# Reordering VectorE's opening in a transformer block, with one weight split moved to GpSimd

## The chip, the core and the metric

The kernel runs on one core of one Trainium2 chip. TensorE does the matmuls; VectorE (DVE), ScalarE (ACT) and GpSimd (POOL) work on tiles beside it, each through its own list of instructions in order; SyncE (SP) issues the DMAs. The metric is device time in microseconds, the median of the runs; lower is better. Before the change it was 455.97 us (three runs, 453.62 to 456.94).

## What is computed

1024 tokens of 256 features go through a feed-forward stage, an attention stage and the feed-forward stage again, each added to the residual `x`. The change touches the first feed-forward stage alone:

```
x = x + 0.5 * ffn(layernorm(x), gate_w, expert_w, expert_b)
x = x + attention(layernorm(x), ...)
x = x + 0.5 * ffn(layernorm(x), gate_w, expert_w, expert_b)

def ffn(x, gate_w, expert_w, expert_b):
    gate_logits = x @ gate_w.T                       # 8 experts
    top_vals, top_idx = top_k(gate_logits, 2)
    w = softmax(top_vals)
    y_all = einsum('td,eod->teo', x, expert_w) + expert_b
    return sum over the two of w * y_all[top_idx]
```

## The kernel before

The tokens are 8 tiles of 128 rows, in two halves of four. The 8 experts are 4 chunks of two. The product of a tile t with a chunk c is a *pair* (t, c): a matrix of 128x512 in one of four PSUM banks (the Y ring). To keep precision, activations and weights are split into a high and a low part (`xhi`, `xlo`, `whi`, `wlo`), and a pair is six matmuls: hi*hi, hi*lo and lo*hi for two halves of the depth (`expert_pair`, L813; the matmuls are L824 to L826).

All experts are computed for all tokens. A *combine* (`combine_pair`, L1294, VectorE) then adds a pair's two experts into `x`, each scaled by the token's weight for it, which is zero where the expert wasn't chosen; it also frees the pair's bank. The weights come from the *routing* (`route`, L1252, VectorE): the gate's logits are copied from PSUM (L1259), the largest are found (L1263), the gap of the two is taken (L1265), ScalarE takes its exponential (`egap`, L620), VectorE meanwhile looks up the indices (L1267), casts them (L1269) and compares them with a list (L1273), and then makes the two weights (L1277 to L1281), `wts` (L1284) and `wstack` (L1291). TensorE transposes `wstack` in the *weights turn* (`weights_turn`, L856), ScalarE drains the result as `wT`, and from it the bias is made (`bias`), which VectorE adds (`add_bias`, L1312).

A half's layer norm has two parts on VectorE: `norm_stats` (L1223; statistics L1230, L1233, and L1235, which adds the epsilon to the variance) and `norm_apply` (L1237), with ScalarE's square root (`root`) between them. The normed tiles are transposed by TensorE (`xnT_turn`, L773, two banks a half), and ScalarE drains each bank and makes `xhi` (`split_drain`, L594). GpSimd makes `xlo` (`low_activations`, L447, L451). The transposes and the weights turn share a ring of two PSUM banks.

The weights of a chunk come by DMA (issue L369), ScalarE rounds them to `whi` (`high_weights`, L604), and the low part is the difference of the two: `low_weights` (L341, one operation of 128x1024, L345). For the first FFN, VectorE makes all four low parts.

Each engine's order is written out by hand. In the opening:

- TensorE (`first_ffn`, L833): the first half's transposes and gate, then chunk 0 for tiles 0 to 3, the weights turn of the first half, chunk 1 for tiles 0 to 3, the transposes of the second half, chunk 2, the second half's gate, bias, chunk 3, bias, then tile 4 with all its chunks, the second weights turn, and tiles 5 to 7.
- VectorE (L1320 on): the first half's norm, low part of chunk 0, the second half's norm, low part of chunk 1, routing of the first half, combines of chunk 0, low part of chunk 2, combines of chunk 1, low part of chunk 3, combines of chunk 2, bias, routing of the second half, combines of chunk 3, and so on.
- ScalarE (`ffn`, L608): drains of the first half with `whi` of chunk 0 between them, the second half's root, `whi` of chunks 1 to 3, the exponential, the drain of `wT`, drains of the second half.
- GpSimd (L455 on): the four `xlo`, then an identity in bf16 (L458) and masks.

SyncE waits for all four low parts before it loads the next weights into the same room (L376).

Of the kernel before, what the change touches and what calls it, by code (L numbers as in the profile page):

```python
# [17 lines left out]
CHUNKS = E // 2  # L18
# [74 lines left out]
FIRST = 4  # L93
# [35 lines left out]
def build(nc, a, out):  # L129
    ctx = ExitStack()  # L130
    with ctx:
# [11 lines left out]
        def sem(name):  # L143
            return ctx.enter_context(nc.semaphore(name))
# [132 lines left out]
        wexp_in = [sem(f"wexp_in{i}") for i in range(CHUNKS)]  # L277
# [38 lines left out]
        def t_use(key):  # L316
            if key in tr.at:
                return tr.use(key)
            i = len(T_ORDER) + T_TAIL.index(key)
            return TB[i % 2], t_full[i % 2], t_free[i % 2], i // 2  # L320
# [20 lines left out]
        def low_weights(engine, f, c, loaded):  # L341

            engine.wait_ge(loaded[c], 16)
            engine.wait_ge(whi_ready, CHUNKS * f + c + 1)
            engine.tensor_tensor(wlo[f][:, c, :, :], wraw[:, c, :, :], whi[:, c, :, :].bitcast(F32), ALU.subtract) \  # L345
                .then_inc(wlo_ready[c], 1)
# [83 lines left out]
        def _(pool):  # L430
# [21 lines left out]
                    .then_inc(xlo_ready, 1)  # L452


            for i in range(4):  # L455
                low_activations(0, i)
            pool.wait_ge(ident_made, 1)
            pool.tensor_copy(identb[:, :], ident[:, :]).then_inc(masks_made, 1)  # L458
# [117 lines left out]
        def _(act):  # L576
            def root(n, half):
                act.wait_ge(var_ready, 2 * n + half + 1)
                act.activation(sd[:, 4 * half:4 * half + 4], varE[:, 4 * half:4 * half + 4], ACT.Sqrt) \
                    .then_inc(sd_ready, 1)  # L580

            def drain(use, dst, src_of, scale=None):
                bank, full, free, prior = use
                act.wait_ge(full, prior + 1)
                if scale is None:
                    act.copy(dst, src_of(bank)).then_inc(free, 1)
                else:
                    act.activation(dst, src_of(bank), ACT.Copy, scale=scale).then_inc(free, 1)
# [15 lines left out]
            def high_weights(c, loaded):  # L604
                act.wait_ge(loaded[c], 16)
                act.copy(whi[:, c, :, :], wraw[:, c, :, :]).then_inc(whi_ready, 1)

            def ffn(f, n):  # L608

                for half in range(2):  # L610
                    split_drain(f, n, 2 * half)
                    if f == 0 and half == 0:
                        high_weights(0, wexp_in)
                    split_drain(f, n, 2 * half + 1)
                    if f == 0 and half == 0:
                        root(0, 1)
                        for c in range(1, CHUNKS):
                            high_weights(c, wexp_in)
                    act.wait_ge(gap_ready, 2 * f + half + 1)
                    act.activation(egap[:, 4 * half:4 * half + 4], gap[:, 4 * half:4 * half + 4], ACT.Exp) \  # L620
                        .then_inc(egap_ready, 1)
                    if f == 1 and half == 0:
                        root(2, 1)
                    drain(t_use(("wT", f, half)), wT[:, BANK * half:BANK * (half + 1)], lambda b: b[0:STACK, :])

            root(0, 0)
# [15 lines left out]
            for i in range(4):  # L642
                k, half = i // 2, i % 2
# [121 lines left out]
        def _(pe):  # L765
            def begin(use):

                bank, full, free, prior = use
                if not isinstance(prior, int) or prior > 0:
                    pe.wait_ge(free, prior)  # L770
                return bank

            def xnT_turn(n, half):  # L773
                for i in (2 * half, 2 * half + 1):
                    use = t_use(("xnT", n, i))
                    bank = begin(use)
                    pe.wait_ge(xn_ready, NT * n + 2 * i + 2)
                    for t in range(2):
                        for k in range(KD):
                            mm = pe.transpose(bank[:, k * 256 + t * P:k * 256 + (t + 1) * P],  # L780
                                              xn[:, 2 * i + t, k * P:(k + 1) * P], ident[:, :])
                    mm.then_inc(use[1], 1)
# [30 lines left out]
            def expert_pair(f, t, c):  # L813
                use = y_use(("y", f, t, c))
                bank = begin(use)
                if t == 0:
                    pe.wait_ge(whi_ready, CHUNKS * f + c + 1)
                    pe.wait_ge(wlo_ready[c], f + 1)
                if t % 2 == 0 and c == 0:
                    pe.wait_ge(xhi_ready, 4 * f + t // 2 + 1)  # L820
                    pe.wait_ge(xlo_ready, 4 * f + t // 2 + 1)
                cols = slice(t * P, (t + 1) * P)
                for k in range(KD):
                    pe.matmul(bank, xhi[:, k, cols], whi[:, c, k, :], start=(k == 0), stop=False)  # L824
                    pe.matmul(bank, xhi[:, k, cols], wlo[f][:, c, k, :], start=False, stop=False)  # L825
                    mm = pe.matmul(bank, xlo[:, k, cols], whi[:, c, k, :], start=False, stop=(k == KD - 1))  # L826
                mm.then_inc(use[1], 1)
# [5 lines left out]
            def first_ffn():  # L833

                for t in range(FIRST):
                    expert_pair(0, t, 0)
                weights_turn(0, 0)
                for t in range(FIRST):
                    expert_pair(0, t, 1)
                xnT_turn(0, 1)  # L840
                for t in range(FIRST):
                    expert_pair(0, t, 2)
                gate(0, 0, 1)
                bias(0, 0)
                for t in range(FIRST):
                    expert_pair(0, t, 3)
                bias(0, 1)
                experts(0, 4)
                weights_turn(0, 1)
                experts(0, 5)  # L850
                bias(0, 2)
                experts(0, 6)
                bias(0, 3)
                experts(0, 7)

            def weights_turn(f, half):  # L856
                use = t_use(("wT", f, half))
                bank = begin(use)
                pe.wait_ge(wstack_ready, 2 * f + half + 1)
                for tt in range(4):  # L860
                    mm = pe.transpose(bank[0:STACK, tt * P:(tt + 1) * P], wstack[:, 4 * half + tt, :].bitcast(F32), ident[:, :])
                mm.then_inc(use[1], 1)
# [53 lines left out]
            for i in range(4):  # L916
                use = yr.use(("absorb_k", i))
                bank = begin(use)
                k, half = i // 2, i % 2
# [290 lines left out]
        def _(dve):  # L1210
# [108 lines left out]

            norm_stats(0, 0)  # L1320
            norm_apply(0, 0)
            low_weights(dve, 0, 0, wexp_in)
            norm_stats(0, 1)
            norm_apply(0, 1)
            low_weights(dve, 0, 1, wexp_in)
            route(0, 0)
            for t in range(FIRST):
                combine_pair(0, t, 0)
            low_weights(dve, 0, 2, wexp_in)
            dve.wait_ge(bhi_ready, 1)  # L1330
# [260 lines left out]
```

## Time and profile before

| | |
|---|---|
| median of 3 runs | 455.97 us (453.62 to 456.94) |
| profiled execution | 456.7 us, its span 455.0 us |
| mean granted TensorE clock | 0.981 of full speed |
| busy, share of the span | PE 94%, DVE 70%, ACT 50%, POOL 45% |
| the first FFN | until about 66 us of the span |

The page gives each engine's busy time over the whole span. The list of waits says what an idle engine waited for; the chain is followed back from the last instruction, at each step to what released it; the timeline lists instructions by start time, with the idle time before them in brackets and what ended it. A row of the timeline with a count merges neighbours of one line. The starts of small operations on VectorE can overlap by a tenth of a microsecond.

### The profile page before, as it was taken

To read this page: it belongs to the slowest core of one execution; us is meant where nothing else is said; L and a number is where in the kernel's file an instruction comes from. 1 tells how busy PE (TensorE), PEld (TensorE's weight loads), DVE (VectorE), ACT (ScalarE), POOL (GpSimd) and SP (SyncE) were. 2 spreads that over 40 slices of the span, in tenths; PEclk is the share of its full clock that TensorE was granted. 3 is DMA by queue.
4 is the path that set the end of the run, shared out by engine and by line. 5 is a ranking of instruction groups with operands and counts; after the bars stand their busy time and mean duration, and the time that the engine had idled before them with its cause. 6 is when DMAs were issued, how large, how long until landed. Compare 5 with 4: busy or idle time off the path is not lost.

```text
span 455.0 us, 7842 instructions
## 1 busy us (share of the span) xinstructions
PE 426.0 (94%) x2668; PEld 331.8 (73%) x2668; DVE 319.4 (70%) x609; ACT 227.9 (50%) x478; POOL 205.2 (45%) x178
## 2 busy tenths in 40 slices
PE   7899999999979899999898998998999999999997
PEld 6688887478756677776676776776776788888885
DVE  4999996373737668659659757857677842689886
ACT  4420104685753766767767677668656523053000
POOL 2130015529373666676586576676672014322000
PEclk9899999997969999999999999999999999999999
DMA  8906002000070745854674584476457994000010
GB/s 276 434 32 173 1 23 95 1 1 0 1 194 15 188 106 125 208 139 103 173 180 105 131 208 116 118 182 157 119 139 188 288 236 100 0 2 0 24 46 25
DMA packets 18447, 52.90 MB, mean 116 GB/s; under 512 B 5488, under 2 KB 8056, under 8 KB 18040
## 3 DMA queue, kind: packets, MB, share of 16 engines
q1 hardware_dynamic: 18424, 52.60, 43.3%
q8 instruction: 13, 0.21, 0.2%
q14 instruction: 10, 0.08, 0.1%
HBM read 13.79 MB, written 1.05 MB: 33 GB/s over the span
## 4 chain that ended last, share of the span: by engine, by line
PE 56%; DVE 15%; SPq 12%; issue 5%; ACT 5%; DMA 4%; POOL 1%; DVEq 1%; ACTq 0%; POOLq 0%
SPq L398 12%; PE C L1113 8%; PE S L1176 6%; PE S L824 5%; PE S L826 5%; PE S L825 5%; DVE room L1457 4%; DMA room<-room 3%; DVE x L1299 3%; PE S L1080 3%; PE S L1082 3%; PE S L1081 3%; DVE negmax L1467 2%; ACT room L714 2%; PE S L922 2%
## 5 line engine op out<-in xcount | busy, mean ns | idle before, releaser
L714 ACT ACTIVATE room<-S,negmax 128x256 f32<-128x256 f32 (+7 forms) x128 | 94.7, 745 | 80.4 <-DVE negmax L1467 64.2
L1467 DVE TENSOR_REDUCE negmax<-S 128x1 f32<-128x1024 f32 (+3 forms) x64 | 64.5, 1009 | 64.6 <-PE S L1085 64.6
L1457 DVE STREAM_TRANSPOSE room<-room 128x768 f32<-128x768 f32 (+4 forms) x96 | 91.3, 960 | 0.0
L1113 PE MATMUL C<-room,values 128*64 128x128 f32 (+1 forms) x864 | 67.6, 311 | 0.0
L1299 DVE SCALAR_TENSOR_TENSOR x<-S,wts,x 128x256 f32<-128x256 f32 x128 | 61.9, 484 | 7.7 <-PE S L826 3.8
L491 POOL TENSOR_TENSOR qT<-qT,cos_room 64x512 f32<-64x512 f32 x30 | 38.4, 1280 | 62.9 <-ACT swapped L669 52.8
L1113 PEld LDWEIGHTS C<-room,values 128*64 128x64 f32 x864 | 51.7, 137 | 12.6 <-issue 0.7
L824 PE MATMUL S<-whi,xhi 128*128 128x512 f32 x128 | 52.2, 408 | 0.6 <-DVE x L1299 0.5
L825 PE MATMUL S<-wlo,xhi 128*128 128x512 f32 x128 | 51.2, 400 | 0.0
L826 PE MATMUL S<-whi,xlo 128*128 128x512 f32 x128 | 51.1, 399 | 0.0
L1080 PE MATMUL S<-k_hi,q_hi 128*128 128x512 f32 (+3 forms) x128 | 48.8, 382 | 1.4 <-POOL q_lo L549 1.0
L1082 PE MATMUL S<-k_hi,q_lo 128*128 128x512 f32 (+3 forms) x128 | 46.2, 361 | 0.0
L1081 PE MATMUL S<-k_lo,q_hi 128*128 128x512 f32 (+3 forms) x128 | 46.0, 360 | 0.0
L492 POOL TENSOR_TENSOR swapped<-swapped,sinT 64x512 f32<-64x512 f32 x30 | 38.5, 1283 | 0.0
L494 POOL TENSOR_TENSOR qT<-qT,swapped 64x512 f32<-64x512 f32 x28 | 35.9, 1281 | 2.2
L451 POOL TENSOR_TENSOR xlo<-cpT_room,xhi 128x512 fp32r<-128x512 f32 x8 | 10.3, 1304 | 46.7 <-ACT xhi L602 46.7
L521 POOL TENSOR_TENSOR rwide<-rsum,ones 128x512 f32<-128x512 f32 x16 | 16.7, 1041 | 32.6 <-DVE rsum L1441 32.0
L1080 PEld LDWEIGHTS S<-k_hi,q_hi 128*128 128x128 f32 x128 | 24.5, 192 | 7.9 <-issue 2.1
L1471 DVE TENSOR_REDUCE negmax<-S 128x2 f32<-128x256 f32 (+3 forms) x32 | 25.8, 808 | 5.5 <-PE S L1085 4.9
L1073 PE MATMUL S<-keysT,qT 128*128 128x128 f32 (+2 forms) x96 | 26.5, 400 | 2.9 <-ACT room L714 2.9
L824 PEld LDWEIGHTS S<-whi,xhi 128*128 128x128 f32 x128 | 24.4, 191 | 6.6 <-DVE x L1299 1.2
L826 PEld LDWEIGHTS S<-whi,xlo 128*128 128x128 f32 x128 | 24.5, 192 | 6.0
(194 smaller groups left out, 762.2 us busy)
## 6 DMA issues: line engine op xcount, KB each, us to landing
room<-room SPq DMA_DIRECT2D x256, 144.0 KB, 2.8
wq_room<-in_expert_w SPq DMA_DIRECT2D x8, 512.0 KB, 6.3
room<-in_W_qc SPq DMA_DIRECT2D x1, 2048.0 KB, 11.9
room<-in_W_o SPq DMA_DIRECT2D x1, 2048.0 KB, 17.7
x<-in_x SPq DMA_DIRECT2D x4, 256.0 KB, 3.3
wq_room<-in_W_qr SPq DMA_DIRECT2D x1, 1024.0 KB, 5.8
ctxT<-in_W_idx SPq DMA_DIRECT2D x1, 1024.0 KB, 4.7
out<-x SPq DMA_DIRECT2D x3, 256.0 KB, 2.1
```

Source lines behind the costliest of these rows:

```text
L398: sp.dma_start(dst[32 * s:32 * s + 32, b * SLOT:(b + 1) * SLOT], src[32 * b:32 * b + 32, s * SLOT:(s + 1) * SLOT]).then_inc(landed[j], 16)
L714: act.activation(slots(stage[j])[:, :, h, at:at + w, :].rearrange("p a k n -> p k a n"), S[u % 3][:, from_col:from_col + w * P].rearrange( ...
L824: pe.matmul(bank, xhi[:, k, cols], whi[:, c, k, :], start=(k == 0), stop=False)
L825: pe.matmul(bank, xhi[:, k, cols], wlo[f][:, c, k, :], start=False, stop=False)
L826: mm = pe.matmul(bank, xlo[:, k, cols], whi[:, c, k, :], start=False, stop=(k == KD - 1))
L1080: pe.matmul(s[:, c:c + n], hi, k_hi[:, c:c + n], start=True, stop=False)
L1081: pe.matmul(s[:, c:c + n], hi, k_lo[:, c:c + n], start=False, stop=False)
L1082: mm = pe.matmul(s[:, c:c + n], lo, k_hi[:, c:c + n], start=False, stop=(c + n < w))
L1113: mm = pe.matmul(cols[64 * h:64 * h + 64, t0:t0 + count, :], values[:, kt, :], blocks.rearrange("p a t n -> p t a n"), start=(kt == 0 and ...
L1299: ins = dve.scalar_tensor_tensor(out=x[:, t, :], in0=bank[:, e * O:(e + 1) * O], scalar=wts[:, t, 2 * c + e:2 * c + e + 1], in1=x[:, t, :] ...
L1457: dve.transpose(out=blocks, in_=blocks).then_inc(staged, 1)
L1467: dve.tensor_reduce(negmax[:, u % 3, h:h + 1], S[u % 3][:, 0:w], AX.X, ALU.max, negate=True).then_inc(negmax_ready, 1)
```

## The change

VectorE: the second half's statistics come ahead of the low part of chunk 0; the low part of chunk 1 is no longer VectorE's; the first routing and the combines of tiles 0 and 1 for chunk 0 come ahead of the second half's `norm_apply`, those of tiles 2 and 3 behind it. GpSimd makes the low part of chunk 1 between its second and third `xlo`. ScalarE makes `whi` of chunks 2 and 3 behind the exponential. TensorE does chunk 1 of tiles 0 to 3 ahead of the weights turn, which then stands directly ahead of the second half's transposes. Nothing else differs; the second FFN has its own order.

```diff
--- before.py
+++ after.py
@@ -452,7 +452,10 @@
                     .then_inc(xlo_ready, 1)
 
 
-            for i in range(4):
+            for i in range(2):
+                low_activations(0, i)
+            low_weights(pool, 0, 1, wexp_in)
+            for i in range(2, 4):
                 low_activations(0, i)
             pool.wait_ge(ident_made, 1)
             pool.tensor_copy(identb[:, :], ident[:, :]).then_inc(masks_made, 1)
@@ -614,13 +617,15 @@
                     split_drain(f, n, 2 * half + 1)
                     if f == 0 and half == 0:
                         root(0, 1)
-                        for c in range(1, CHUNKS):
-                            high_weights(c, wexp_in)
+                        high_weights(1, wexp_in)
                     act.wait_ge(gap_ready, 2 * f + half + 1)
                     act.activation(egap[:, 4 * half:4 * half + 4], gap[:, 4 * half:4 * half + 4], ACT.Exp) \
                         .then_inc(egap_ready, 1)
                     if f == 1 and half == 0:
                         root(2, 1)
+                    if f == 0 and half == 0:
+                        for c in range(2, CHUNKS):
+                            high_weights(c, wexp_in)
                     drain(t_use(("wT", f, half)), wT[:, BANK * half:BANK * (half + 1)], lambda b: b[0:STACK, :])
 
             root(0, 0)
@@ -834,9 +839,9 @@
 
                 for t in range(FIRST):
                     expert_pair(0, t, 0)
-                weights_turn(0, 0)
                 for t in range(FIRST):
                     expert_pair(0, t, 1)
+                weights_turn(0, 0)
                 xnT_turn(0, 1)
                 for t in range(FIRST):
                     expert_pair(0, t, 2)
@@ -1319,12 +1324,13 @@
 
             norm_stats(0, 0)
             norm_apply(0, 0)
+            norm_stats(0, 1)
             low_weights(dve, 0, 0, wexp_in)
-            norm_stats(0, 1)
+            route(0, 0)
+            for t in range(2):
+                combine_pair(0, t, 0)
             norm_apply(0, 1)
-            low_weights(dve, 0, 1, wexp_in)
-            route(0, 0)
-            for t in range(FIRST):
+            for t in range(2, FIRST):
                 combine_pair(0, t, 0)
             low_weights(dve, 0, 2, wexp_in)
             dve.wait_ge(bhi_ready, 1)
```

## Rows read from the trace of the kernel before

**Rows 1.** the page, busy time of the engines

```profile
PE 426.0 (94%) x2668; PEld 331.8 (73%) x2668; DVE 319.4 (70%) x609; ACT 227.9 (50%) x478; POOL 205.2 (45%) x178
```

**Rows 2.** what TensorE waited for, 0 to 67 us: total, times, longest us

```profile
PE S L861 <- DVE wstack L1291: 1.6, 1, 1.6
PE S L824 <- DVE x L1299: 0.5, 2, 0.3
```

**Rows 3.** chain that ended last, 0 to 67 us: start, us, what

```profile
11.82 1.33 DVE stats L1230 x4
20.73 0.41 DVE x L1299
24.80 1.23 DVE wlo L345
30.66 2.32 DVE wlo L345
42.21 0.50 PE S L824
42.70 0.23 PE S L825
```

**Rows 4.** stretches: us; PE, PEld, DVE, ACT, POOL busy (instructions); PEclk, DMA, GB/s

```profile
12.70:16.30 3.60, 3.60 (x10) 2.83 (x9) 3.12 (x16) 2.51 (x4) 0.28 (x1) 0.53 1.00 427
...
42.20:66.00 23.80, 23.76 (x106) 19.14 (x107) 22.31 (x54) 2.07 (x3) 0.00 (x0) 1.00 0.00 1
```

**Rows 5.** timeline of VectorE in the opening

```profile
10.45 1.38 DVE L345 TENSOR_TENSOR wlo<-wq_room,whi 128x1024 fp32r<-128x1024 f32 x1 [2.40 <-ACT whi L606]
14.03 0.18 DVE L1242 RECIPROCAL rs<-sd 128x4 f32<-128x4 f32 x1 [0.27 <-ACT sd L579]
17.28 0.19 DVE L1259 COPY logits<-M 128x32 f32<-128x32 f32 x1
17.90 0.17 DVE L1265 TENSOR_TENSOR gap<-top 128x4 f32<-128x4 f32 x1
18.66 0.17 DVE L1269 CAST topf<-topi 128x8 f32<-128x8 uint32 x1
19.08 0.16 DVE L1277 TENSOR_SCALAR w<-egap 128x4 f32<-128x4 f32 x1
```

**Rows 6.** timelines of ScalarE and of GpSimd in the opening

```profile
10.85 0.62 ACT L602 CAST xhi<-cpT_room 128x512 fp32r<-128x512 f32 x1
13.90 2.93 ACT L606 CAST whi<-wq_room 128x1024 fp32r<-128x1024 f32 x3
16.85 1.28 ACT L620 ACT_TABLE_LOAD   x1
...
9.47 1.27 POOL L451 TENSOR_TENSOR xlo<-cpT_room,xhi 128x512 fp32r<-128x512 f32 x1 [6.97 <-ACT xhi L602]
11.55 1.43 POOL L451 TENSOR_TENSOR xlo<-cpT_room,xhi 128x512 fp32r<-128x512 f32 x1 [0.80 <-ACT xhi L602]
29.35 2.55 POOL L451 TENSOR_TENSOR xlo<-cpT_room,xhi 128x512 fp32r<-128x512 f32 x2 [16.38 <-ACT xhi L602]
31.83 1.30 POOL L458 CAST identb<-ident 128x128 bf16<-128x128 f32 x1
```

**Rows 7.** timeline near the end: GpSimd's four L345, VectorE's L1235 beside the last

```profile
381.56 9.31 POOL L345 TENSOR_TENSOR wlo<-wq_room,whi 128x1024 fp32r<-128x1024 f32 x4 [11.20 <-DMA room<-room]
...
389.39 1.51 DVE L1235 TENSOR_SCALAR varE<-mv 128x4 f32<-128x4 f32 x1
```

**Rows 8.** DMA issues between 4.20 and 4.65 us: size, us to landing

```profile
wq_room<-in_expert_w SPq DMA_DIRECT2D x1, 512.0 KB, 6.0
```

**Rows 9.** timeline of TensorE: start, us, engine, line, what [idle before it]

```profile
18.89 0.40 PE L826 MATMUL S<-whi,xlo 128*128 128x512 f32 x1
27.40 1.04 PE L780 MATMUL S<-ident,room 128*128 128x128 f32 x8
28.19 0.48 PE L824 MATMUL S<-whi,xhi 128*128 128x512 f32 x1
```

## The prediction, made before the changed kernel ran

> **What bounds the kernel now.** I read four views in this order. The busy times first: TensorE is busy for 94% of the span, VectorE for 70% [rows 1], so what can be won on one stage is TensorE's idle time in it. Then TensorE's waits in the stretch that the change touches: 1.6 us for the routing (wstack, the input of the first weights turn), and twice, 0.5 us in all, for a combine that frees a Y bank [rows 2]. Then the chain that ended last: from 11.82 to 42.2 us it does not run over TensorE but over VectorE without a gap (second half's norm, L345, routing, combines, L345 of chunk 2 and 3, combines, second routing), and it passes to TensorE at 42.21, where the pair of tile 4, chunk 0 starts [rows 3]. So VectorE's list of work sets the opening twice: it makes TensorE idle at 19 to 21.7 us, and again at 42. From 42.2 to 66 us TensorE is busy for 23.76 of 23.80 us [rows 4], so whatever is won at 42.21 reaches the end of the first FFN, and what follows it is started by that end. The stage to price is therefore "when does pair (4, 0) start", now 42.21.
>
> **Part 1: the second half's statistics move ahead of L345.** VectorE idles 2.40 us before L345 of chunk 0 at 10.45 [rows 5], so from 8.05. The statistics took 1.94 us on the chain, from 11.82 [rows 3] to 0.27 us before the reciprocal at 14.03 [rows 5]; so they fit into the hole, and the 1.94 us and the 0.27 us for the root leave the chain. Not quite for nothing: their last operation, a small L1235, falls at about 9.8, while GpSimd's first xlo runs from 9.47 to 10.74 [rows 6]. The row for that pair of operations is at the end of the kernel: an L1235 issued at 389.39 beside GpSimd's last L345 takes 1.51 us and ends at 390.90, where the four L345 end at 390.87 [rows 7]. So I let L1235 end at 10.77. L345 of chunk 0 then runs 10.8 to 12.0 at 1.23 us [rows 3], against 11.83 now (10.45 + 1.38) [rows 5]. Cost 0.2 us for the first expert pair, whose other input (gate bank, whi) is there by then.
>
> **Part 2: chunk 1's low part goes to GpSimd.** It takes one L345 off VectorE, 1.23 us, and puts one on GpSimd: 9.31 us for four [rows 7], 2.33 us each. It waits for the second xlo (now 11.55 + 1.43 = 12.98 [rows 6]; about 13.2, because it starts when L345 of chunk 0 ends) and for ScalarE's whi of chunk 1: xhi ends at 11.47, the root follows without a wait, and one of the three casts (2.93 us) takes 0.98 [rows 6], so 12.7; the chunk itself lands 6.0 us after its issue, by 10.7 [rows 8]. GpSimd thus ends at about 15.6. TensorE wants it after chunk 0's 24 matmuls, now at 18.89 + 0.23 = 19.12 and then 0.2 later, so 3.7 us of cover. Queued behind the waiting instruction on GpSimd are the other two xlo, whose data come after 26 us, and the masks: nothing waits.
>
> **Part 3: the routing moves to 12.0 and meets that GpSimd operation.** Its first operations read PSUM or take one input. The subtraction L1265, 0.62 us into the routing (17.28 to 17.90) [rows 5], would be issued at 12.66, with xlo running until 13.2; I let it end at 13.25. Its price is covered, since ScalarE's Exp has to wait for the table load: 1.28 us [rows 6] behind the cast that ends at 12.7, so 13.95, then 0.2. The index searches take VectorE to 13.9. Then comes the cast L1269, and GpSimd's L345 stands from 13.25 to 15.6. Here I bound from both sides. If small operations slip past GpSimd, only Exp counts: egap at 14.15, and from L1277 to the first combine it is 20.73 - 19.08 = 1.65, so combines begin at 15.8. If L1269 is held as L1235 was, it ends at 15.65, and 20.73 - 18.83 = 1.90 later combines begin, at 17.55. If L1269 gets through but the tensor_scalar L1277, the same operation and shape as L1235, is held, it is 15.65 + 20.73 - 19.24 = 17.14. I take 17.55, nearest to the row that shows a small operation held to the end. The Trainium skill, page "SBUF — State Buffer", section "Who interferes with whom", says that VectorE operations in a two-port mode, and those with two inputs in SBUF while GpSimd reads SBUF, fully block behind GpSimd's instruction. By that rule the equality tests L1273, which stand between L1269 and L1277, are held whatever L1269 does, and the start is between 17.3 and 17.55. No row here shows a small two-input operation beside GpSimd, and the sum goes by the row of L1235.
>
> **Part 4: the norm of the second half stands between two combines.** From its first reciprocal at 14.03 to the routing at 17.28, less one L345 (1.2), it costs 2.1 us [rows 5]. A pair's combine is (24.80 - 20.73) / 4 = 1.02 us [rows 3]. So bank 0 comes free at 18.57, bank 1 at 19.6, bank 2 at 17.55 + 2.03 + 2.1 + 1.02 = 22.7, bank 3 at 23.7, and L345 of chunk 2 starts at 23.7, where it now starts at 24.80: VectorE is 1.1 us ahead.
>
> **Part 5: TensorE.** Chunk 0 ends at 19.3. Chunk 1, no longer behind the weights turn, starts at once; six matmuls at 0.23 [rows 3] are 1.39 us, so its tiles 0 and 1 end at 22.1, and tile 2 waits for its bank until 22.7, 0.6 us, and restarts with 0.50 in place of 0.23 [rows 3]. It ends at 22.75 + 0.27 + 2.78 = 25.8. Weights turn and xnT turn now follow each other: four and eight transposes, at 0.79 us for eight (27.40 to 28.19) [rows 9], so 1.2 us. The second xnT bank is the one that ScalarE drains wT from: a drain of that size is 0.6 us [rows 6], beside 0.4 us of transposes, so a new wait of about 0.25. Chunk 2 starts at 27.3, now 28.19 [rows 9]. From there to pair (4, 0) the list is unchanged: 42.21 - 28.19 less the 0.3 us wait [rows 2] is 13.7, so 41.0. VectorE frees its bank 1.1 us earlier than now, at 41.1. The later decides: pair (4, 0) starts at about 41.1.
>
> **Part 6: what costs nothing.** L345 of chunk 3 ran 2.32 us [rows 3], beside the two xlo and the identity's cast (29.35 to 33.1) [rows 6]. In the changed order xlo and L345 both come about 1.1 us earlier, so that collision stays. Chunks 2 and 3 of whi move behind Exp and end at about 16.1; their reader starts at 23.7, so 7.6 us of cover; behind them ScalarE has only the wT drain, at 26. SyncE's wait for all four low parts ends with chunk 3's, about 1.1 us earlier.
>
> **Sum.** 1.1 us. The profiled execution took 456.7 us, span 455.0; so 455.6 there. The median of the runs is 455.97, 0.7 below that execution; on it 454.9.
>
> **Rivals.** (A) *GpSimd holds nobody.* Combines begin at 15.8, TensorE never waits for bank 2 (free at 21.0, wanted at 22.1): chunk 1 ends at 24.9, chunk 2 starts at 26.3, pair (4, 0) at 40.1, gain 2.1: 453.8. For it: L1265 to L1284 touch 4 to 32 elements a partition. Against: L1235 has four [rows 7]. (B) *GpSimd's L345 goes ahead of L1265.* L1265 then ends at 15.65, combines begin 20.73 - 18.07 = 2.66 later, 18.3, and gain falls to 0.35: 455.6. For it: xlo and L345 stand directly behind each other. Against: the identity's cast, directly behind an xlo, took 1.30 us at 31.83 [rows 6] while VectorE's L345, issued at 30.66 [rows 3], ended at 32.98: the one that had waited longer went first. The same page and section of the Trainium skill says that issue order decides who blocks; by that VectorE goes first here too, which is why (B) is kept low. (C) *The other side: TensorE's clock.* Between 12.7 and 16.3 us the granted clock was 0.53, the lower level of 1.2 GHz, after an engine that had waited and turned tiles [rows 4]. If the new wait at 22 us brought such a stretch back, it costs (1 - 0.53) x 3.6 = 1.7 us on TensorE's side and decides from 1.1 us on: 455.97 - 1.1 + 1.7 = 456.6, slower. Against: the 1.6 us wait of now brought no such fall. (D) *The gain doesn't arrive*: something after 66 us that does not hang on the first FFN's end takes it back: 456.0. Nothing I saw in the waits names one.
>
> **How the numbers follow.** Forecast 0.52; A 0.20; B 0.13; C 0.07; D 0.08. The three runs before lie from 453.62 to 456.94, so a median carries over 1 us of its own; 1% (4.6 us) is about what a measurement of this kernel can tell from no change, and none of the cases reaches it. The cases lie from 453.8 to 456.6; with that scatter the range is 452.8 to 456.9. Faster by over 1%: 0.04, for A with scatter; within: 0.93; slower by over 1%: 0.03, for C with scatter.
>
> **What would show it.** The L1235 of the second half ends with the first xlo, near 10.8. GpSimd shows one L345 of about 2.3 us from 13.3. In the first routing one of L1269 to L1277 lasts 1.3 us or more, and ends with that L345; a normal 0.17 there speaks for A, a long L1265 for B. TensorE's 1.6 us wait on wstack is gone, a wait of about 0.6 us on x at 22 us stands in its place, a short one appears inside the xnT turn, and pair (4, 0) starts near 41.1. Wrong it would be if chunk 1 waited for wlo, or if the opening gained as said and the end did not.

## The result: 0.6% faster, more than forecast

After the change the median is 452.35 us (451.16 to 453.31, 7 runs); the kernel before, run beside it, has 455.15 (453.21 to 456.94, 7 runs). The ratio is 0.994 [0.9913, 0.9968], a gain of 2.8 us (1.5 to 4.0). Two repeats of the unchanged pair gave 0.9962 [0.9938, 0.9986] and 0.9935 [0.9906, 0.9963]. Over all runs whose clock is on record, 132 of before have a median of 454.65 and 26 of after 452.61: 2.0 us. The forecast was 454.9, 1.1 us below the 455.97 of the three runs known then, with 452.8 as its lower end; 452.35 lies below that.

The profiled execution of after took 453.31 us, with a span of 451.6 and a mean granted clock of 0.989; that of before had 456.7, 455.0 and 0.981. Lines below L460 of the old code stand three to five lower now (the first pair matmul is L829, `varE` L1240, the gap L1270, the cast L1274, the combine L1304). The busy times hardly move, against [rows 1]:

```profile
PE 422.7 (94%) x2668; PEld 329.8 (73%) x2668; DVE 319.9 (71%) x608; ACT 227.4 (50%) x478; POOL 207.3 (46%) x179
```

TensorE's waits from 0 to 67 us, against [rows 2]: wstack is gone, one wait for a combine's bank and one inside the transposes' ring have come.

```profile
PE S L829 <- DVE x L1304: 1.1, 1, 1.1
...
PE S L785 <- ACT wT L589: 0.2, 1, 0.2
```

VectorE's timeline in the opening (start us, us, what; in brackets the idle time before it and what ended it):

```profile
10.05 0.96 DVE L1240 TENSOR_SCALAR varE<-mv 128x4 f32<-128x4 f32 x1
11.17 1.22 DVE L345 TENSOR_TENSOR wlo<-wq_room,whi 128x1024 fp32r<-128x1024 f32 x1 [0.16 <-ACT whi L609]
...
13.64 2.27 DVE L1270 TENSOR_TENSOR gap<-top 128x4 f32<-128x4 f32 x1
...
18.50 2.04 DVE L1304 SCALAR_TENSOR_TENSOR x<-S,wts,x 128x256 f32<-128x256 f32 x4
...
24.76 1.22 DVE L345 TENSOR_TENSOR wlo<-wq_room,whi 128x1024 fp32r<-128x1024 f32 x1
...
30.62 2.08 DVE L345 TENSOR_TENSOR wlo<-wq_room,whi 128x1024 fp32r<-128x1024 f32 x1
```

GpSimd's timeline of the same execution, against [rows 6]:

```profile
9.71 1.27 POOL L451 TENSOR_TENSOR xlo<-cpT_room,xhi 128x512 fp32r<-128x512 f32 x1 [7.22 <-ACT xhi L605]
12.27 1.28 POOL L451 TENSOR_TENSOR xlo<-cpT_room,xhi 128x512 fp32r<-128x512 f32 x1 [1.29 <-ACT xhi L605]
13.51 2.39 POOL L345 TENSOR_TENSOR wlo<-wq_room,whi 128x1024 fp32r<-128x1024 f32 x1
```

And ScalarE's, where the first cast of weights waits for its chunk:

```profile
10.01 1.04 ACT L609 CAST whi<-wq_room 128x1024 fp32r<-128x1024 f32 x1 [0.38 <-DMA wq_room<-in_expert_w]
```

The small `varE` operation lasts 0.96 us, until the first xlo is done, and the gap of the routing, four elements a partition, 2.27 us, until GpSimd's L345 is done. That is rival B of the prediction, in this execution: the chunk's DMA landed late (0.38 us of waiting at ScalarE), so the routing came behind GpSimd and not ahead of it. The chain of after, against [rows 3]:

```profile
23.74 0.50 PE S L829
...
27.91 0.66 PE S L785 x4
...
42.01 0.42 PE S L829
```

From 23.74 us on the chain stays on TensorE but for one drain of ScalarE (`wT`, 27.28), where that of before stays on VectorE until 42.21. Pair (4, 0) starts at 41.93 by the timeline (the chain counts it from the end of the matmul ahead of it, 42.01), 0.3 us ahead of before. Yet the two spans differ by 3.4 us. Where the rest lies is seen in stretches of 100 to 140 us (columns as in [rows 4]; the granted clock is the third from the end). Of before:

```profile
100.00:118.00 18.00, 18.00 (x102) 14.94 (x102) 6.58 (x13) 11.81 (x29) 12.72 (x11) 0.81 0.00 1
126.00:138.00 12.00, 9.70 (x38) 6.31 (x39) 3.36 (x6) 7.19 (x14) 8.85 (x8) 0.72 0.81 197
```

Of after:

```profile
100.00:118.00 18.00, 18.00 (x101) 14.97 (x101) 6.62 (x12) 11.52 (x28) 12.68 (x11) 0.81 0.00 1
126.00:138.00 12.00, 10.01 (x51) 6.13 (x50) 5.02 (x9) 6.97 (x14) 10.54 (x10) 1.00 0.79 197
```

Both have a stretch near 110 us in which TensorE was granted less than 2.4 GHz. Before has a second one from 126 to 138 us, and after has none: (1 - 0.72) x 12 = 3.4 us of clock. Nothing in the diff touches that place. I call such a stretch at the lower level (1.2 GHz) a low stretch. This pair of profiles says little about the change, since the two executions differ in a place that it doesn't touch.

### The profile page after: what moved, and what is told of

It is laid out like the page before. It is cut to its first block, busy times and chain, and to the rows that moved or that the text cites. A ratio compares the mean times of both kernels' runs of the same rounds, so it can differ in the third digit from the quotient of the medians.

```text
span 451.6 us, 7842 instructions
## 1 busy us (share of the span) xinstructions
PE 422.7 (94%) x2668; PEld 329.8 (73%) x2668; DVE 319.9 (71%) x608; ACT 227.4 (50%) x478; POOL 207.3 (46%) x179
## 3 DMA queue, kind: packets, MB, share of 16 engines
HBM read 13.79 MB, written 1.05 MB: 33 GB/s over the span
## 4 chain that ended last, share of the span: by engine, by line
PE 61%; DVE 11%; SPq 10%; issue 5%; ACT 5%; DMA 4%; POOL 1%; DVEq 1%; ACTq 0%; POOLq 0%
SPq L398 10%; PE C L1118 9%; PE S L829 6%; PE S L1181 6%; PE S L831 6%; PE S L830 6%; DVE room L1463 4%; PE S L1085 3%; DMA room<-room 3%; DVE negmax L1473 3%; PE S L1087 3%; PE S L1086 3%; ACT room L719 2%; PE S L927 2%; PE S L952 2%
## 5 line engine op out<-in xcount | busy, mean ns | idle before, releaser
L1304 DVE SCALAR_TENSOR_TENSOR x<-S,wts,x 128x256 f32<-128x256 f32 x128 | 61.9, 483 | 7.7 <-PE S L831 3.6
L829 PE MATMUL S<-whi,xhi 128*128 128x512 f32 x128 | 52.1, 407 | 1.1 <-DVE x L1304 1.1
L829 PEld LDWEIGHTS S<-whi,xhi 128*128 128x128 f32 x128 | 24.4, 191 | 7.1 <-DVE x L1304 1.7
```

Of the source, the lines that this page charges most:

```text
L1304: ins = dve.scalar_tensor_tensor(out=x[:, t, :], in0=bank[:, e * O:(e + 1) * O], scalar=wts[:, t, 2 * c + e:2 * c + e + 1], in1=x[:, t, :] ...
```

## The experiments

Two theories stood after the result. *Opening*: the change wins 1 to 2 us before 66 us, and the rest is which executions were drawn. *Clock*: the change also makes the low stretches of the clock rarer, by moving what comes after it, or by the waits that it takes away. The label is that of the expectation; ratios are to runs of before taken beside it.

### The unchanged kernels again

> The kernel before, unchanged, to see whether its runs are of one kind. Theory 1 (the missing 1.7 us of the gain is TensorE's clock behind the opening: the stretch at the lower level near 128 to 136 us that the profile of before has and that of after has not): the runs fall in two groups, mean granted clock near 0.981 with 455 to 457 us and near 0.989 with 453 to 454. Theory 2 (the gain is all made in the opening, and the two profiles happen to show a late opening after the change): all runs have one clock, near 0.981, and the times scatter without groups.

> The changed kernel, unchanged. The runs of before fall in two groups by their mean granted clock: 26 of 47 at 0.987 and over (median 453.4) and 21 at 0.985 and under (median 455.9); the seven runs of after were all at 0.989 or over. Theory 1 (after the change the low stretch near 128 us comes in fewer executions): at most 3 of 12 runs at 0.985 and under, median 452.4. Rival (chance: the share is as before): 4 to 7 of 12 at 0.985 and under, and a median near 453.5. At 0.987 and over both expect 452.3, 1.1 under before, which is the gain of the opening alone.

> The changed kernel once more, for the share of its runs at 0.985 and under, which is 3 of 19 so far against 49 of 117 of the kernel before and 7 of 24 with 1.1 us of matmuls behind the first FFN. Theory 1 (the change lowers the share): 0 to 3 of 12, median 452.5. Rival (chance): 4 to 7 of 12, median 453.3 or more.

before_again: 455.59 us (452.74 to 457.72, 12 runs), ratio 1.0013 [0.9982, 1.0044]. after_again: 452.71 (451.5 to 454.87, 12 runs). after_third: 452.68 (451.44 to 453.1, 7 runs). The mean granted clock of a run takes few values, and the time goes with it. All runs of the two unchanged kernels whose clock is on record:

| mean granted clock | before: runs, median us | after: runs, median us |
|---|---|---|
| up to 0.982 | 47, 456.28 | 1, 454.87 |
| 0.984 to 0.985 | 9, 455.72 | 3, 453.51 |
| 0.987 to 0.989 | 76, 453.31 | 16, 452.61 |
| 0.991 and more | none | 6, 451.48 |

The spread of before is thus mostly the clock's, and the three runs known at the time of the prediction (455.97) lay 1.3 us above the median of 132. After the change the clock is higher: 4 of 26 runs at 0.985 and under, where before has 56 of 132. Row by row the gain is 1.4, 2.2 and 0.7 us, the first two from one and three runs of after. So the mean clock doesn't part the gain into an opening and a clock: low stretches at different places give the same mean.

In after_third the opening goes as the forecast had it. VectorE:

```profile
10.01 0.95 DVE L1240 TENSOR_SCALAR varE<-mv 128x4 f32<-128x4 f32 x1
...
12.80 0.45 DVE L1270 TENSOR_TENSOR gap<-top 128x4 f32<-128x4 f32 x1
...
13.84 1.77 DVE L1274 CAST topf<-topi 128x8 f32<-128x8 uint32 x1
...
17.43 2.04 DVE L1304 SCALAR_TENSOR_TENSOR x<-S,wts,x 128x256 f32<-128x256 f32 x4
...
23.69 1.23 DVE L345 TENSOR_TENSOR wlo<-wq_room,whi 128x1024 fp32r<-128x1024 f32 x1
```

GpSimd:

```profile
13.19 2.39 POOL L345 TENSOR_TENSOR wlo<-wq_room,whi 128x1024 fp32r<-128x1024 f32 x1
```

The gap ends at 13.25, the cast L1274 is held to 15.61, the combines start at 17.43, L345 of chunk 2 at 23.69, and pair (4, 0) at 40.86. The nine profiled executions that have this routing beside this L345 (eight of kernels with the whole new opening, and turn_order_undone below) split: five go this way and four hold the gap. In the four ScalarE had waited for the chunk's DMA for 0.38 to 1.41 us, in the five for 0.29 at most.

### The opening, part by part

What one opening is worth is read from the first pair to pair (4, 0), which takes out most of when the chunk's DMA landed. It is 30.28 us in before, 29.11 in after, 28.67 in after_third. TensorE in after_third:

```profile
12.19 0.76 PE L829 MATMUL S<-whi,xhi 128*128 128x512 f32 x1
...
40.86 0.50 PE L829 MATMUL S<-whi,xhi 128*128 128x512 f32 x1
```

The same is read at the last matmul of the first FFN, where a gain has to be to be kept.

**stats_hoist_undone**: after, with the statistics back behind L345.

```diff
             norm_apply(0, 0)
-            norm_stats(0, 1)
             low_weights(dve, 0, 0, wexp_in)
+            norm_stats(0, 1)
             route(0, 0)
```

> The changed kernel with the second half's statistics behind the low part of chunk 0 again. Theory (the statistics in VectorE's hole are the main part): the root and so whi of chunk 1 come 2 us later, GpSimd's low part runs later and holds the routing longer, the first combine starts near 19.4 in place of 17.4, and from the first pair to pair (4,0) it takes 30.5 to 30.9 us, as much as before the change (30.28). Rival (the hoist saves little): 29.2 or less.

One profile: 29.93 us from the first pair to pair (4, 0), combines from 19.25. With all else of the change in place the hoist is thus worth 1.2 us against the mean of the new opening (28.74, below); the time expected without it, 30.5 to 30.9, was too long. In VectorE's timeline the hold stays and only takes another victim, the two-input equality tests:

```profile
15.20 0.17 DVE L1274 CAST topf<-topi 128x8 f32<-128x8 uint32 x1
15.40 2.36 DVE L1278 TENSOR_TENSOR hot<-iota,topf 128x32 f32<-128x32 f32 x2
```

**turn_order_undone**: after, with TensorE's weights turn ahead of chunk 1 again.

```diff
+                weights_turn(0, 0)
                 for t in range(FIRST):
                     expert_pair(0, t, 1)
-                weights_turn(0, 0)
                 xnT_turn(0, 1)
```

> The changed kernel with TensorE's order of before: the weights turn ahead of chunk 1. After the change wstack is there near 17.3 us, ahead of the end of chunk 0 near 19.4, and bank 2 is what chunk 1 waits for. Theory (VectorE's list decides, not TensorE's order): from the first pair to pair (4,0) it takes 28.4 to 28.7 us, as in the changed kernel (28.67 in its third profile), and the wait on wT goes. Rival (TensorE's new order is a part of the gain): 29.1 us or more and a wait on wstack of 0.4 or more.

28.68 us from the first pair to pair (4, 0): in this one profile TensorE's new order is worth nothing. There is no wait on wstack either: it is the earlier routing that takes it away.

**low1_on_vector**: after, with chunk 1's low part on VectorE, behind the first two combines.

```diff
-            low_weights(pool, 0, 1, wexp_in)
...
                 combine_pair(0, t, 0)
+            low_weights(dve, 0, 1, wexp_in)
             norm_apply(0, 1)
```

> The changed kernel with the low part of chunk 1 on VectorE again, behind the first two combines; GpSimd has none. Theory of the shared access: the first routing has no operation over 0.6 us and the first combine starts near 16.4, 2.1 us earlier than in the changed kernel; L345 then costs 1.2 of that, so pair (4,0) starts 0.5 to 0.9 us earlier than in the changed kernel, and at equal clock the time is 451.5 to 451.9: GpSimd's help is worth less than nothing as it is placed. Rival (GpSimd's part is what makes the gain): pair (4,0) starts 1.2 us later than in the changed kernel, time 453.5 at equal clock.

452.45 us (450.81 to 455.89, 12 runs), ratio 0.9963 [0.9931, 0.9994]: by the median no different from after. Nothing is held (gap 0.26, cast 0.17), combines start at 16.22, and VectorE's own L345 takes most of the time back; 28.42 us to pair (4, 0), 0.25 less than in after_third where 0.5 to 0.9 was expected. The 1.23 us that GpSimd takes off VectorE are thus paid for by what it holds.

**pool_waits_route**: after, with GpSimd's L345 kept back until the routing is done.

```diff
                 low_activations(0, i)
+            pool.wait_ge(wstack_ready, 1)
             low_weights(pool, 0, 1, wexp_in)
```

> The changed kernel, with GpSimd's low part of chunk 1 held until the first routing is done. Theory of the shared access (GpSimd's operation holds VectorE's small operations in the routing): L1270 of the first routing falls from 2.27 to under 0.6 us, the first combine starts near 16.4 in place of 18.5, TensorE's 1.1 us wait on x near 22 us goes, pair (4,0) starts 1.2 to 1.5 us earlier than in the changed kernel, near 40.5, and the time is near 451. Rival (VectorE is held by something else, or chunk 1 then waits for its low part): L1270 stays long, or a wait on wlo of 1 us or more appears, and the time stays at 452.4 or rises.

451.56 us (450.24 to 453.89, 12 runs), ratio 0.993 [0.9902, 0.9959]. VectorE:

```profile
12.96 0.33 DVE L1271 TENSOR_TENSOR gap<-top 128x4 f32<-128x4 f32 x1
...
13.88 0.17 DVE L1275 CAST topf<-topi 128x8 f32<-128x8 uint32 x1
...
16.00 2.04 DVE L1305 SCALAR_TENSOR_TENSOR x<-S,wts,x 128x256 f32<-128x256 f32 x4
...
22.43 1.23 DVE L345 TENSOR_TENSOR wlo<-wq_room,whi 128x1024 fp32r<-128x1024 f32 x1
```

GpSimd:

```profile
16.16 2.44 POOL L345 TENSOR_TENSOR wlo<-wq_room,whi 128x1024 fp32r<-128x1024 f32 x1 [2.89 <-DVE wstack L1297]
```

Without the hold the combines start 1.43 us earlier than in after_third; from the first pair to pair (4, 0) it is 28.04 us, 0.63 less, and to the last matmul of the first FFN 51.14, 0.96 less. The 2.44 us of L345 now lie beside the combines, which read one input from PSUM and still take 0.51 each. Its median is 1.05 us below that of the 26 runs of after. Measured side by side, the same step (pool_waits_fill against after_fill_ahead, below) is 0.94 us, in six runs each that overlap.

### A shift of what comes after

Both kernels, with matmuls that nobody reads, about 1 and 3 us of them, at the end of the first FFN: if the clock's later stretches hung on the moment at which attention starts, a delay would bring them back.

```diff
             first_ffn()
+            use = c_use(("bias", 0, 3))
+            pe.wait_ge(use[2], use[3] + 1)
+            for _ in range(N):
+                pe.matmul(C[:, 0:P], ident[:, :], ident[:, :], start=True, stop=True)
```

N is 5 in after_plus_1us, after_plus_1us_again and before_plus_1us, and 13 in after_plus_delay and before_plus_delay.

> The changed kernel with 13 more matmuls of the identity behind the first FFN, about 1.4 us of TensorE alone. Theory 1 (whether the low clock comes near 128 us depends on when the work arrives there): not 1.4 us more but either that, near 453.8 at the same clock of 0.989, or near 456.5 with a clock of 0.981 or less. Theory 2: 453.8 and the clock unchanged.

> The kernel before with the same 13 matmuls behind the first FFN. Theory 1: the time does not rise by 1.4 us; where the low stretch near 128 us goes with the shift, it stays at 454 to 455 with a clock of 0.988, though work was added. Theory 2: 455.15 + 1.4 = 456.6, clock 0.981.

> The changed kernel with 5 matmuls of the identity behind the first FFN: 13 took 2.89 us, so 1.1 us, which brings all that follows back to where it stood before the change. Theory of the shift (the share hangs on when the work arrives behind the opening): 4 to 7 of 12 runs at a clock of 0.985 and under, median 454.5 or more. Rival (the share hangs on what TensorE does in the opening): as few as after the change, median 453.5.

> The kernel before with the same 5 matmuls, 1.1 us. Theory of the shift: the share differs from that of before, either way. Rival (the opening's own pattern): the share of before, 5 of 12 or so at 0.985 and under, and a median 1.1 us over before.

> The changed kernel with the 5 matmuls (1.1 us) behind the first FFN a second time, for its share: 5 of 12 runs were at 0.985 and under, against 3 of 19 of the changed kernel. Theory of the shift: 4 to 7 of 12 again, median 454.2 or more. Rival (the opening's own pattern): 1 to 3 of 12, median 453.7.

Thirteen matmuls took 2.9 us on TensorE, not the 1.4 expected (from the last pair's start to the next transposes 4.3 us, against 1.4 in after). 12 runs each:

| kernel | median us | runs at a clock of 0.985 and under |
|---|---|---|
| after_plus_delay | 455.16 | 1 |
| before_plus_delay | 456.54 | 2 |
| after_plus_1us | 454.5 | 5 |
| after_plus_1us_again | 453.83 | 2 |
| before_plus_1us | 455.62 | 7 |

After pays most of the 2.9 us (2.55 over 452.61), before only 1.9 over 454.65. The plain shift theory wanted after with 1 us to look like before; 7 of 24 lies between 4 of 26 and 56 of 132. By counts alone it is not settled.

### What the profiles of these runs show of the clock

The granted clock of four stretches, from the view of stretches, one row per profiled execution:

| kernel | 0 to 20 us | 20 to 34 | 100 to 120 | 120 to 145 |
|---|---|---|---|---|
| before | 0.91 | 1.00 | 0.83 | 0.86 |
| before_again | 0.91 | 1.00 | 0.83 | 0.93 |
| before_plus_delay | 0.91 | **0.88** | 0.83 | 1.00 |
| before_plus_1us | 0.91 | **0.88** | 0.91 | 0.93 |
| before_fill | 0.83 | 1.00 | 0.91 | 1.00 |
| before_fill_ahead | 0.91 | **0.88** | 0.91 | 1.00 |
| after | 0.91 | 1.00 | 0.83 | 1.00 |
| after_again | 0.83 | 1.00 | 0.91 | 0.93 |
| after_third | 0.91 | 1.00 | 0.91 | 0.93 |
| 11 others with the new routing | 0.83 or 0.91 | 1.00 in all | 0.83 to 1.00 | 0.93 or 1.00 |

The second column is the find. Three of six executions with the old opening have a low stretch at 20 to 34 us, and none of fourteen with the new one. Here is TensorE's wait in before_plus_1us, whose opening is that of before:

```profile
21.39 0.60 PE L861 MATMUL S<-ident,wstack 128*72 128x128 f32 x4 [1.55 <-DVE wstack L1295]
```

The stretches:

```profile
20.00:22.00 2.00, 0.60 (x4) 0.37 (x4) 1.82 (x9) 0.00 (x0) 0.00 (x0) 1.00 1.07 457
22.00:24.00 2.00, 1.79 (x5) 1.40 (x6) 1.86 (x5) 0.58 (x1) 0.00 (x0) 0.60 0.93 397
24.00:26.00 2.00, 2.00 (x7) 1.56 (x6) 1.89 (x4) 0.00 (x0) 0.00 (x0) 0.55 0.21 74
26.00:28.00 2.00, 2.00 (x10) 1.65 (x9) 1.90 (x4) 0.00 (x0) 0.00 (x0) 1.00 0.00 0
```

And the same of before, which waited 1.6 us there and kept its clock:

```profile
22.00:24.00 2.00, 2.00 (x10) 1.60 (x9) 1.86 (x5) 0.09 (x1) 0.00 (x0) 1.00 0.88 365
24.00:26.00 2.00, 2.00 (x10) 1.60 (x9) 1.93 (x3) 0.00 (x0) 0.00 (x0) 1.00 0.02 8
```

In before_plus_1us TensorE is idle for 1.4 of the first two microseconds (the wait on wstack), and the clock falls behind it. I call this the fall. Of the five profiles with a wait on wstack of 1.5 us or more, three fell behind it; the sixth, before_fill, had a low clock before it, reached the weights turn late and waited only 0.3 us. What parts the three from the other two is when the clock had come up behind the first pairs: the granted clock from 16 to 18 us was 1.00, 0.97 and 1.00 in the three that fell, 0.95 in before and 0.79 in before_again. Six executions with the new opening had 0.99 or 1.00 there, and none fell: with the clock up as early, it is the wait that differs.

The price: from the first pair to pair (4, 0) the three with the fall took 31.02, 31.33 and 31.23 us (mean 31.19), the three without 30.28, 30.28 and 29.62 (30.06); eight with the opening of after took 28.63 to 29.11 (28.74). So at pair (4, 0) the change wins 1.3 us in an execution without the fall and 2.45 in one with it. Not all of the fall is kept: from the first pair to the last matmul of the first FFN the three with it took a mean of 54.3 us, the three without 53.5, the eight 52.2. There the change wins 1.3 and 2.1 us, and 1.7 if half of the executions fall, of the 2.0 us between the pooled medians. That it is about half is known from six profiles. The eight runs of before_fill_ahead (below), in which a later low stretch is out of the way, fit it: four took 452.48 to 452.69 us and four 453.74 to 454.06, and the profiled one, which has the fall, took 454.0; for the other seven no profile shows it.

### A fill in the later wait

At 127 us, in attention, TensorE waits for `rwide`, a tile that GpSimd makes and TensorE transposes into the PSUM bank `M`; and behind that wait before has its second low stretch. Before, in TensorE's timeline:

```profile
129.79 1.09 PE L1093 MATMUL M<-ident,rwide 128*128 128x128 f32 x4 [2.30 <-POOL rwide L521]
130.53 0.78 PE L1080 MATMUL S<-k_hi,q_hi 128*128 128x512 f32 x1
...
138.91 0.50 PE L1080 MATMUL S<-k_hi,q_hi 128*128 128x512 f32 x1
```

After:

```profile
129.14 0.63 PE L1098 MATMUL M<-ident,rwide 128*128 128x128 f32 x4 [2.00 <-POOL rwide L524]
...
135.69 0.50 PE L1085 MATMUL S<-k_hi,q_hi 128*128 128x512 f32 x1
```

The same wait (2.30 and 2.00 us) is followed once by low and once by full clock. **before_fill** and **after_fill** put eight matmuls behind the wait for the bank `M` (the semaphore `m_free`):

```diff
                 pe.wait_ge(m_free, prior)
+                if isinstance(group, int) and group == 0:
+                    for _ in range(8):
+                        pe.matmul(M[:, 0:P], ident[:, :], ident[:, :], start=True, stop=True)
                 pe.wait_ge(rwide_ready, group + 1)
```

> The kernel before with 8 matmuls of the identity (0.22 us each by the 13 that took 2.89, so 1.8 us) in TensorE's wait on rwide of the first attention body, which is 2.30 us in the profile of before and stands directly ahead of the second low stretch. Theory (that wait brings the stretch): runs at a mean granted clock of 0.985 and under fall from 38 of 82 to 2 of 12 or fewer, the median falls from 454.7 to 453.3 or under, with nothing of the opening changed. Rival (the stretch comes from what TensorE did earlier): the share stays near one half, median 454.7 to 455.

> The changed kernel with the same 8 matmuls. Theory: few runs at 0.985 and under, median 452.2, so 1.1 under before_fill: the opening's gain alone. Rival: as the changed kernel without them, 452.6, 2 or 3 of 12 at 0.985 and under.

456.13 and 454.07 us (12 runs each): slower by 1.5 each than the pooled medians, with 8 and 2 of 12 runs at a clock of 0.985 and under, where the theory wanted at most 2 in the first. `m_free`, ScalarE's copy out of the bank, ends nearly as late as `rwide`, so the fill didn't lie in the wait but behind it, on the path. So they don't test the theory. **route_free_fill** had the same fault, together with pool_waits_route and the weights turn one tile earlier:

```diff
-                for t in range(FIRST):
+                for t in range(FIRST - 1):
                     expert_pair(0, t, 1)
                 weights_turn(0, 0)
+                expert_pair(0, FIRST - 1, 1)
```

> A version from what the runs showed: GpSimd's low part of chunk 1 waits for the first routing, the weights turn stands ahead of chunk 1's last tile in place of directly ahead of the second half's transposes, and the 8 matmuls stand in the wait on rwide. Expected: no wait of TensorE on x or wT between 14 and 45 us, pair (4,0) 0.2 us earlier than with the routing free alone, and 450.5 to 451.3. Rival (the later drain of wT or VectorE's list sets pair (4,0) anyway): as with the routing free alone, 451.2 at equal clock.

453.89 us (451.81 to 455.46, 12 runs); what the fill cost hides what the order may have won. In its profile TensorE waits for nothing more once the pairs have begun, but its clock is low for longer at the start (0.83 up to 20 us), and pair (4, 0) comes 28.62 us behind the first pair, against 28.04 in pool_waits_route at 0.91: the order's worth stays open.

**before_fill_ahead**, **after_fill_ahead** and **pool_waits_fill** (on pool_waits_route) fill ahead of both semaphores, into a score bank that is free by then:

```diff
+                if isinstance(group, int) and group == 0:
+                    pe.wait_ge(probs_ready, exps_until(6))
+                    for _ in range(8):
+                        pe.matmul(S[0][:, 0:P], ident[:, :], ident[:, :], start=True, stop=True)
                 pe.wait_ge(m_free, prior)
```

> The kernel before with the 8 matmuls of the identity ahead of TensorE's wait for the M bank (they write a score bank that is free there), so that they stand inside the wait of 2.0 to 2.3 us near 128 us and not behind it, where they cost 1.2 us in the run before. Theory (that wait brings the second low stretch): no stretch from 126 to 138 us in the profile, runs at 0.985 and under fall from 42% to 2 of 12 or fewer and none at 0.981, median 453.2 at no added work on the path. Rival (what TensorE does before and after that wait brings it): a share near 5 of 12, median 454.5.

> The changed kernel with the same 8 matmuls in the same place. Theory: median 452.1, few runs at 0.985 and under, and the difference from before_fill_ahead is the opening's gain alone, 1.1 us. Rival: 452.6 with 2 of 12 at 0.985 and under, and a difference of 2 us.

> GpSimd's low part waiting for the first routing, and the 8 matmuls ahead of the wait for the M bank. Theory: the two add up: 1.1 us under after_fill_ahead, 451.0, the fastest of all. Rival: 451.6, as without the matmuls.

| kernel | median us, runs | ratio |
|---|---|---|
| before_fill_ahead | 453.21, 8 | 0.9954 [0.9927, 0.9981] |
| after_fill_ahead | 451.59, 6 | 0.9916 [0.9889, 0.9943] |
| pool_waits_fill | 450.65, 6 | 0.9903 [0.9871, 0.9935] |

In before_fill_ahead the fill (each matmul shows as two) leaves 0.48 us of the wait, and the matmuls behind it run at full clock (0.48 us, where before took 0.78 for the same one):

```profile
127.29 2.03 PE L1093 MATMUL S<-ident 128*128 128x128 f32 x16
129.81 0.63 PE L1097 MATMUL M<-ident,rwide 128*128 128x128 f32 x4 [0.48 <-POOL rwide L521]
130.19 0.48 PE L1080 MATMUL S<-k_hi,q_hi 128*128 128x512 f32 x1
```

All three show 1.00 from 120 to 145 us, and only one of their 20 runs has a clock under 0.987. Of the fourteen profiles without any fill eleven have a low stretch there. So a wait that costs nothing by itself, since its end is set elsewhere, costs clock, and matmuls that compute nothing give it back: 1.8 us in before. The difference between the first two, 1.6 us, is the opening's worth with this stretch out of the way; the slowest run of after_fill_ahead (452.46) is under the fastest of before_fill_ahead (452.48). pool_waits_fill has the lowest median here, 4.4 us under the runs of before beside it.

## Why the prediction missed

**Baseline.** The forecast was 455.97 - 1.1, and 455.97 was the median of three runs; 132 runs have 454.65. Three runs were too few for a kernel whose runs lie 3.0 us apart by their clock (the profiled execution had the lowest level, 0.981), and 1.3 of the 2.3 us between the forecast and the pooled median of after (452.61) are this. I gave the median "over 1 us of its own" and then let the range begin at rival A plus scatter, as if the scatter of the baseline and a larger gain couldn't come together. And 1% as what a measurement "can tell from no change" was too coarse: each of the three measurements of the pair, at 0.4 to 0.7%, excludes a ratio of 1.

**The gain: rival C's reason failed.** I asked of the clock only whether the *new* wait at 22 us could bring a low stretch, and set it aside because "the 1.6 us wait of now brought no such fall". One execution stood for all. The wait of before does bring it, in three of five profiles with that wait, and the change takes the wait away. So the clock was a gain of the change where I had it as a loss of 1.7 us: 1.1 us on pair (4, 0) where it happens, 0.8 at the end of the first FFN, about 0.4 on an average of executions. The opening without it wins 1.3 us where 1.1 was forecast, so 0.2 more. These are 1.7 of the pooled 2.0 us; the last 0.3 is assigned to nothing that was shown. "Whatever is won at 42.21 reaches the end" held for the 1.3 us, and of the fall's 1.1 us 0.3 was lost on the way; rival D fell, since after_fill_ahead is 1.6 us under before_fill_ahead at the end of the kernel.

**Parts 1 and 2, right.** `varE` ends at 10.96 (forecast 10.77), with the first xlo; the first pair starts at 12.19 (12.13). GpSimd's L345 runs from 13.19 to 15.58 (13.25 to 15.6). stats_hoist_undone adds what I hadn't said: without this hoist the rest of the change wins 0.1 of the 1.3 us, by one profile.

**Part 3, right, with rival B beside it.** The bound that I took, held to the end, is the one that holds: cast until 15.61 (15.65), combines from 17.43 (17.55). In four of nine profiles the gap is held instead (rival B), and combines start at 18.5 to 19.15; I gave B 0.13. What decides is whether VectorE reaches the gap ahead of GpSimd's L345, and that goes with when the chunk landed. That the two-input tests are held for 2.36 us in stats_hoist_undone agrees with the Trainium skill, page "SBUF — State Buffer", section "Who interferes with whom", by which a VectorE operation with two inputs in SBUF contends with a GpSimd operation that reads SBUF. The cast (1.77 us) and `varE` (0.96), one-input operations of 8 and 4 elements, were held too; in which mode they ran no trace shows. Rival A, nobody held, is refuted by all nine.

**Parts 4 to 6, right.** L345 of chunk 2 at 23.69 (23.7); TensorE's wait for bank 2 0.3 us and in the transposes 0.2 (0.6 and 0.25); chunk 2 at 27.26 (27.3), pair (4, 0) at 40.86 (41.1), without a wait, so that VectorE's bank is no longer what comes last there. Chunk 3's L345 still collides (2.08 us in after). That TensorE's new order by itself is worth nothing, the sum implied and the one profile of turn_order_undone agrees.

**Open.** Whether the later low stretches (100 to 145 us) come less often because of the change. Behind 100 us the profiles of both kernels have all patterns, and the shifts gave no clear answer. Why the clock comes up earlier in some executions than in others, which goes with the fall, isn't shown either. That the wait on wstack brings the fall rests on the profiles: no run fills that wait in the kernel before. An earlier landing of chunk 0 wasn't tried.

## What to carry to other kernels

Before pricing a change of a microsecond, look at how the runs of the *unchanged* kernel spread and whether their mean granted clock explains it; one profile is one draw, and a wait of TensorE may have a price in clock that this draw doesn't show. A GpSimd operation on SBUF can hold even VectorE's smallest operations until it ends (here `varE`, the gap, the cast and the equality tests; not the index searches): keep it out of a chain of them (here one wait, about 1 us), and put it beside work that reads PSUM. A wait of TensorE whose end is set elsewhere can be filled with matmuls that nobody reads, if they stand ahead of the semaphore that ends it last (1.8 us here in before).

## What was unexpected of the hardware

- The mean granted clock of a run takes few values (0.981, 0.985, 0.989, 0.992 in most), and 0.008 of 455 us, 3.6 us, is about the 3.0 by which the medians of before at the lowest and the 0.987 to 0.989 level differ.
- The same wait of TensorE, 1.5 to 1.7 us long at the same place, is followed by a low clock (0.55 to 0.60 over two microseconds each in before_plus_1us) in three executions and by 1.00 in two; in the three the clock had come up earlier.
- An operation of four elements a partition (the gap) took 2.27 us beside GpSimd's 2.39 in after, and 0.17 when alone in before.
- Which of two engines goes first, and so which operation is held, changes from execution to execution, with the landing of a DMA (late in four of nine).
